# A state-space and mixture-of-experts kernel: routing in 16 VectorE instructions, and the residual x1 summed in PSUM by TensorE

## The chip, the cores and the metric

One NeuronCore of a Trainium2 chip runs the whole program. The metric is the device time of one execution in microseconds; less is better. The engines are TensorE (PE, with its weight loads as PEld), VectorE (DVE), ScalarE (ACT), GpSimd (POOL) and SyncE (SP), which here only issues DMAs. Each runs its own list of instructions in order and waits on semaphores for the others.

## What is computed

x has 16 sequences of 512 tokens with 128 features. Two blocks follow each other, each modulated per sequence by vectors (shift, scale and gate: sa, ca, ga and sb, cb, gb) from a small matmul:

```
ga = (2 * (ga >= 0) - 1) * max(|ga|, 0.25)          # gb alike
h  = layernorm(x) * (1 + ca) + sa
x  = x + ga * ssm(h)            # in_proj, conv + silu, x_proj, softplus, scan, silu(z) gate, out_proj
h  = layernorm(x) * (1 + cb) + sb
x  = x + gb * ffn(h)            # 8 experts, each token goes to its argmax expert alone
scan:  h[t] = exp(dt[t] * A) * h[t-1] + dt[t] * u[t] * B[t];   y[t] = sum over 16 states of h[t] * C[t]
```

The scan runs in fp32 over 256 channels and 16 states for each sequence. Only the first residual sum (called x1 here), its gate ga, and the routing, that is, the row to which each token is sorted by its expert, are touched by the change.

## The kernel before

The 16 sequences are worked in 8 chunks of 2 (`CH_B` = 2, `CT` = 1024 tokens, `TT` = 8 tiles of 128 tokens). A software pipeline runs over them: turn i scans chunk i, prepares chunk i + 1 (layer norm, projections, convolution, softplus), finishes chunk i - 1 (gate, out_proj, x1, second layer norm, logits) and routes chunk i - 2. Turns 2 to 6 are a loop; turns 0, 1 and 7 to 9 are written out, with parts missing. After the turns come the expert matmuls over the sorted tokens.

A turn has 16 steps, one for each half of the channels and pair of states. Work that isn't the scan is hung in between at half steps, by a number: `part` 7 is ahead of scan 7, `part` 7.5 behind it. Step k on the engines:

- `drives(i, k)` (PE, at part k): the input of scan k into `drive`, 16 matmuls for each of the two sequences.
- `exps(i, k)` (ACT, two steps ahead, at part k - 1.5): the decay of scan k, two operations of 1024 elements.
- `scans(i, k)` (DVE, at part k + 0.5): four scan instructions of 512 elements into `h`, a ring of four.
- the product with C (POOL, L597): `h` times `c_rep`. `vector_done` makes POOL wait before some of the products until named DVE operations are over; before product 6 it waits for x1. Between the products of steps 3 to 8 POOL issues the scatters of the routed chunk (`scatter`, L547).
- `sums(i, k - 2)` (PE, at part k + 0.5): transposes of `h` that sum the states in PSUM, `y`.

All other PE results go through two PSUM banks, `side`. `PREPARE`, `SCAN`, `FINISH` and `ROUTE` list the groups (out, xT, conv, ...) with their part; sorted, they take the two banks in turn, and `claim` makes PE wait until the group that had the bank before has been read.

The finish of a chunk: `gate` multiplies y by silu(z) on DVE (part 4); at part 6.5 PE multiplies by w_out with tokens on the partitions (`out0`, `out1`, L1291); at part 7 DVE multiplies by the gate row `mod_bc`, which a DMA brings for every chunk, and adds to x1, which holds x by then (L976, L980). `moments` (L889, L894) takes the statistics of x1 at part 7.5, those of the chunk after next at part 8.5; `shifts` (L907) stands at part 10.5, and ACT writes the normalised h2 at part 11 (L677).

Routing of a chunk on DVE: a one-hot `first` of the expert at part 1; PE counts, with it as the moving operand, the tokens that are earlier in the tile (`rank0`, matrix `earlier`) and all of the tile (`rank1`, matrix of ones). At part 3 a scan over the tiles adds the counts up from `next_row`, and the row of each token is counts - of_tile + in_tile, taken at its expert.

What stands behind the Silu of the preparation matters too: at part 7.5 ACT loads the table of Silu, writes four tiles `u` from the convolution groups (L733) and four `zs` from the z groups, and loads the table of exp again. PE has conv0 at part 7, conv1 at 7.5 (L1227), z at 8 and 8.5.

Of the kernel before, what the change touches and what calls it, by code (L numbers as in the profile page):

```python
# [24 lines left out]
F32 = mybir.dt.float32  # L25
# [6 lines left out]
P = 128  # L32
# [51 lines left out]
FINISH = ([(3.5, f"yT1{b}") for b in range(CH_B)] + [(6.5, f"out{b}") for b in range(CH_B)]  # L84
# [37 lines left out]
def adaln_block(nc, x, cT, wmod, w_inT, w_outT, vecs, w_xT, w_dtT, w_routerT, w_fc, w_projT, out):  # L122
# [4 lines left out]
    mod_rows_d = dram("mod_rows_d", [BATCH, 2 * D], F32)  # L127
# [7 lines left out]
    with ctx:  # L135
# [13 lines left out]
        earlier = sb("earlier", [P, P], BF16)  # L149
# [20 lines left out]
        mod_cols = sb("mod_cols", [P, 4, BATCH], F32)  # L170
# [26 lines left out]
        mod_bc = sb("mod_bc", [P, CH_B, D], F32)  # L197
# [15 lines left out]
        slot_f = sb("slot_f", [P, TT], F32)  # L213
        slot_i = sb("slot_i", [P, TT], I32)
        next_row = sb("next_row", [P, EXPERTS], F32)
# [84 lines left out]
        s_xr, s_modbc = sem("s_xr"), sem("s_modbc")  # L300
# [62 lines left out]
        def reader(name, j, f):  # L363
# [11 lines left out]
            if kind in ("out", "hT", "hR", "logit"):  # L375
                return {"out": s_ga, "hT": s_h2T, "hR": s_h2, "logit": s_logit}[kind], 2 * f + n[0] + 1
# [3 lines left out]
        N_WEIGHTS, N_CONST, LINKS = 10, 21, 15  # L380
# [3 lines left out]
        def _(sp):  # L384
# [12 lines left out]
            sp.wait_ge(s_modrow, 1)  # L397
            sp.dma_start(mod_rows_d.rearrange("b (k d) -> b k d", d=D), mod_out).then_inc(s_modout, 16)
# [27 lines left out]
            def turn(i, scan, prepare, finish, route):  # L426
                f = i - 1
                if finish:
                    if not known(f, 1):
                        sp.wait_ge(s_x1out, 16 * f)  # L430
                        sp.wait_ge(s_used, 16 * f)
                    sp.dma_start(x1[:, :, :], x_v[f]).then_inc(s_xr, 16)
                    sp.dma_start(mod_bc[:, :, :], mod_rows_d[bass.ds(f * CH_B, CH_B), 0:D].partition_broadcast(P)
                                 ).then_inc(s_modbc, 16)
# [6 lines left out]
                if finish:  # L441
# [69 lines left out]
        def _(pool):  # L511
# [972 lines left out]
```

## Time and profile before

| | |
|---|---|
| time, median of 3 runs | 1057.31 us (1057.11 to 1058.0) |
| time of the profiled execution | 1061.31 us |
| its span, first to last instruction | 1059.5 us |
| mean granted clock of PE | 0.836 of full |
| busy: DVE, PE, POOL, ACT | 944.1, 736.5, 677.2, 638.6 us |
| turns 0 to 9 | about 45 to 895 us |
| expert matmuls | about 900 to 1055 us |

Busy times are of the one profiled execution. The matmuls are pipelined and their ends are modelled, so PE's share says less than that of the others. An operation that waits for a port or for memory counts as busy. The granted clock is the share of 2.4 GHz at which PE was let run; 0.5 is its low level, 1.2 GHz.

### The profile page before, as it was taken

The page shows a single profiled execution, that of the slowest core. Times are in us where ns is not written, and L with a number is a line of the kernel's source. Part 1 is how long each engine was busy: PE and PEld are TensorE (multiplying, and loading weights), DVE is VectorE, ACT ScalarE, POOL GpSimd, SP SyncE. Part 2 cuts the span into 40 slices and gives each one's busy share as a digit, 9 for nine tenths or more (in the row PEclk, how much of TensorE's full clock was granted, in tenths as well). Part 3 has the DMA queues.
Part 4 walks back from the last instruction along what each step waited for, and adds up shares of the span by engine and source line. Part 5 has one row for each costly group of instructions (what it writes and reads, how often), then busy time and mean ns, then how long its engine had stood idle before and what let it go on. Part 6 is the DMA issues. An engine that isn't in the chain of part 4 may idle for free.

```text
span 1059.5 us, 25213 instructions
## 1 busy us (share of the span) xinstructions
PE 736.5 (70%) x9124; PEld 638.1 (60%) x9124; DVE 944.1 (89%) x1461; ACT 638.6 (60%) x877; POOL 677.2 (64%) x289
## 2 busy tenths in 40 slices
PE   3457576776867686777776867777656730899995
PEld 1155565565656565665666656666645630899995
DVE  2499999999999999999999999999999954688885
ACT  4778586777686578757775787577634320333431
POOL 1057666765886687669766866786588343256665
PEclk9669879987888798869788887888797865899998
DMA  2400230042124113511340133114201726444542
GB/s 66 161 3 19 82 106 21 3 160 66 44 67 154 46 51 75 161 50 40 89 152 28 53 124 104 36 48 160 66 24 38 223 84 197 118 132 130 138 135 63
DMA packets 79615, 93.17 MB, mean 88 GB/s; under 512 B 8145, under 2 KB 64801, under 8 KB 79521
## 3 DMA queue, kind: packets, MB, share of 16 engines
q1 hardware_dynamic: 73120, 74.44, 23.7%
q0 software_dynamic: 6400, 17.34, 4.5%
q8 instruction: 75, 1.23, 0.5%
q14 instruction: 20, 0.16, 0.0%
HBM read 66.79 MB, written 20.77 MB: 83 GB/s over the span
## 4 chain that ended last, share of the span: by engine, by line
DVE 56%; issue 15%; PE 14%; ACT 4%; DMA 3%; SPq 3%; DVEq 2%; POOL 2%; POOLq 0%; ACTq 0%
DVE h L1067 42%; PE y L1356 3%; PE drive L1417 3%; PE y L1430 3%; DVE stat L889 2%; DVE late_w L900 2%; DVE e_dt L913 2%; ACT decay L658 1%; DMA h<-mod_rows_d 1%; POOL sorted_d L547 1%; DMA decay<-sorted_d 1%; PE drive L1337 1%; DVE dt L918 1%; SPq L475 1%; DVE du_parts L935 1%
## 5 line engine op out<-in xcount | busy, mean ns | idle before, releaser
L597 POOL TENSOR_TENSOR h<-h,c_rep 128x2048 f32<-128x2048 f32 x125 | 510.6, 4085 | 267.3 <-DVE h L1067 85.6
L1067 DVE TENSOR_TENSOR_SCAN h<-decay,drive 128x512 f32<-128x512 f32 x512 | 580.3, 1198 | 11.5 <-PE drive L1337 9.7
L658 ACT ACTIVATE decay<-dt,a_neg 128x1024 f32<-128x1024 bf16 x256 | 279.1, 1143 | 77.7 <-DVE h L1067 77.5
L1356 PE MATMUL y<-ident_f,h 128*128 128x128 f32 x2048 | 319.5, 323 | 1.0 <-DVE h L1073 0.5
L1356 PEld LDWEIGHTS y<-ident_f,h 128*128 128x128 f32 x2048 | 295.7, 171 | 12.8 <-issue 5.7
L1337 PE MATMUL drive<-late_w,duT 64*128 64x64 bf16 x4096 | 109.3, 201 | 194.5 <-DVE h L1067 189.4
L1337 PEld LDWEIGHTS drive<-late_w,duT 64*128 64x128 bf16 x4096 | 81.8, 101 | 237.3 <-DVE h L1067 201.0
L619 POOL DMA_INDIRECT out<-h2T,ids x72 | 88.6, 1231 | 68.8 <-DVE h2T L1167 52.1
L850 ACT ACTIVATE u<-drive 128x512 f32<-128x512 f32 x72 | 43.0, 598 | 85.7 <-PE drive L1417 80.9
L547 POOL DMA_INDIRECT sorted_d<-h,slot_i x64 | 68.3, 1067 | 38.7 <-DMA h<-mod_rows_d 16.0
L1417 PE MATMUL drive<-decay,c_rep 128*128 128x128 f32 x576 | 70.1, 282 | 0.7 <-ACT decay L841 0.7
L1417 PEld LDWEIGHTS drive<-decay,c_rep 128*128 128x128 f32 x576 | 68.5, 199 | 1.1 <-ACT decay L841 1.1
L1430 PE MATMUL y<-c_rep,zs 128*128 128x128 f32 x576 | 67.3, 275 | 0.0
L1430 PEld LDWEIGHTS y<-c_rep,zs 128*128 128x128 f32 x576 | 65.7, 192 | 0.0
L1152 DVE TENSOR_TENSOR zs<-u 128x512 f32<-128x512 f32 x72 | 46.4, 687 | 21.4 <-ACT u L850 20.4
L1142 DVE COPY c_rep<-late_w 128x1024 f32 x72 | 50.6, 702 | 13.1 <-issue 10.7
L706 ACT COPY duT<-side 128x1024 bf16<-128x1024 bf16 x32 | 30.8, 1015 | 27.7 <-PE side L1274 19.5
L900 DVE TENSOR_TENSOR late_w<-ident_pair,bT 128x1024 bf16<-128x1024 bf16 x64 | 41.7, 674 | 1.8 <-ACT bT L752 1.8
L720 ACT ACTIVATE h2T<-side,mod_cols 128x512 bf16<-128x512 f32 x16 | 12.0, 776 | 43.2 <-PE side L1212 43.0
L1227 PE MATMUL side<-xin,conv_diag 128*128 128x512 bf16 x128 | 33.6, 402 | 2.1 <-DVE e_dt L976 1.4
L677 ACT ACTIVATE h<-x,shift,rstd 128x128 f32<-128x128 f32 x64 | 25.5, 482 | 13.6 <-DVE shift L907 8.5
L1274 PE MATMUL side<-ident_b,du_parts 128*128 128x128 bf16 x256 | 24.1, 269 | 13.6 <-ACT v_dt L760 10.3
(149 smaller groups left out, 822.1 us busy)
## 6 DMA issues: line engine op xcount, KB each, us to landing
c_rep<-c_rows_d SPq DMA_DIRECT2D x64, 512.0 KB, 7.2
decay<-sorted_d SPq DMA_DIRECT2D x72, 128.0 KB
decay<-sorted_d SPq DMA_DIRECT2D x72, 64.5 KB
x_sb<-x_in SPq DMA_DIRECT2D x9, 512.0 KB, 4.0
x<-x_in SPq DMA_DIRECT2D x8, 512.0 KB, 6.1
h<-x SPq DMA_DIRECT2D x8, 512.0 KB, 3.9
h<-mod_rows_d SPq DMA_DIRECT2D x16, 256.0 KB, 12.0
late_w<-w_fc_in SPq DMA_DIRECT2D x8, 256.0 KB, 5.9
```

What stands on the lines that cost most here:

```text
L547: pool.indirect_dma_start(out=sorted_d, out_offset=bass.IndirectOffsetOnAxis(ap=slot_i[:, t:t + 1], axis=0), in_=h2[:, t, :], in_offset=No ...
L597: pool.tensor_tensor(hk, hk, c_rep[:, pair, :, :], ALU.mult).then_inc(s_hc, 1)
L619: pool.indirect_dma_start(out=out, out_offset=bass.IndirectOffsetOnAxis(ap=ids[:, n, 2 * pair + t:2 * pair + t + 1], axis=0), in_=expert_y ...
L658: last = act.activation(decay[:, DECAY_SLOT[k], s, :], dt[:, half, :], ACT.Exp, scale=a_neg[:, half, 2 * pair + s:2 * pair + s + 1])
L900: dve.tensor_tensor(diag[:, pair, :, :].rearrange("p k (t s) -> p k t s", s=2), ident_pair[:, :, :].unsqueeze(1).to_broadcast([P, NBLK, BL ...
L1067: last = dve.tensor_tensor_scan(h[:, k % H_RING, s, t0], decay[:, DECAY_SLOT[k], s, t0], pairs[:, :, s], 0.0, ALU.mult, ALU.add)
L1142: dve.tensor_copy(tile_w[:, RING * n + r, :], flat_weights[:, bass.ds(e * (2 * HID), 2 * HID)]).then_inc(s_tw, 1)
L1152: dve.tensor_tensor(act2[:, r, :], relu[:, r, :], relu[:, r, :], ALU.mult).then_inc(s_sq, 1)
L1337: last = pe.matmul(drive[:, b, at:at + 2 * BLK], duT[rows, half, b * BLK_B + n, :], diag[rows, pair, b * BLK_B + n, :], start=True, stop=True)
L1356: last = pe.matmul(y[:, b, q * P:(q + 1) * P], h[:, k % H_RING, s, t0:t0 + P], ident_f[:, :], start=first and q == 0, stop=final and q == ...
L1417: last = pe.matmul(drive[:, r // 2, (r % 2) * HID + c * P:(r % 2) * HID + (c + 1) * P], tile_w[:, RING * n + r, c * P:(c + 1) * P], sorted ...
L1430: last = pe.matmul(y[:, r // 2, (r % 2) * D:(r % 2 + 1) * D], act2[:, r, c * P:(c + 1) * P], tile_w[:, RING * n + r, HID + c * D:HID + (c ...
```

## The change

1. out_proj is turned round: w_out is the stationary operand, the gated y the moving one, four matmuls of 512 columns in place of 16 of 128, at part 5. The result has the features on the partitions, so the gate ga is one number per partition.
2. ACT applies the gate while it copies the result from PSUM to `gated_T` (in the memory of `e_dt`), at part 5, ahead of the casts of xin.
3. PE sums x1 in PSUM: one fp32 matmul of the identity with x (512 columns), then four fp32 transposes of `gated_T` on top, for each sequence: groups `xs0` at part 6.5 and `xs1` at part 7.
4. ACT copies both sums to x1 at part 7. The four DVE operations at part 7, the DMA of `mod_bc` and POOL's wait for x1 are gone.
5. ga is kept as a column (`mod_cols[:, 4]`) and gb as a row, so the clamp of the gates at the start is done on two smaller tiles.
6. Routing at part 3 has six instructions for nine: matrix `not_earlier` (-1 where `earlier` had 0) gives in_tile - of_tile in one count, `carry` adds the row of the chunk before in the same instruction that copies the counts, and the last reduce writes integers.

```diff
-FINISH = ([(3.5, f"yT1{b}") for b in range(CH_B)] + [(6.5, f"out{b}") for b in range(CH_B)]
+FINISH = ([(3.5, f"yT1{b}") for b in range(CH_B)] + [(5, f"out{b}") for b in range(CH_B)]
+          + [(6.5 + b / 2, f"xs{b}") for b in range(CH_B)]
...
@@ SP
-                    sp.dma_start(mod_bc[:, :, :], mod_rows_d[bass.ds(f * CH_B, CH_B), 0:D].partition_broadcast(P)
-                                 ).then_inc(s_modbc, 16)
@@ POOL, vector_done
-                if k == 6 and finish:
-                    pool.wait_ge(s_x1, 2 * i)
@@ ACT, finish_part
+                if k == 5:
+                    act.wait_ge(s_dt, 2 * (f + 1))
+                    for b in range(CH_B):
+                        src, at = take(banks, f"out{b}"), bass.ds(f * CH_B + b, 1)
+                        act.activation(gated_T[:, b * SEQ:(b + 1) * SEQ], src, ACT.Copy, scale=mod_cols[:, 4, at]
+                                       ).then_inc(s_ga, 1)
+                if k == 7:
+                    for b in range(CH_B):
+                        src = take(banks, f"xs{b}").rearrange("p (q d) -> p q d", d=D)
+                        act.copy(x1[:, b * (SEQ // P):(b + 1) * (SEQ // P), :], src).then_inc(s_x1, 1)
@@ DVE, finish_part
-                if k == 7:
-                    dve.wait_ge(s_xr, 16 * (f + 1))
-                    dve.wait_ge(s_modbc, 16 * (f + 1))
-                    for b in range(CH_B):
...
-                        dve.tensor_tensor(gated_out[:, tiles, :], side[:, banks.bank(name), :].rearrange(
-                            "p (q d) -> p q d", d=D), mod_bc[:, b:b + 1, :].to_broadcast([P, SEQ // P, D]), ALU.mult
-                            ).then_inc(s_ga, 1)
-                        dve.wait_ge(s_ga, 2 * f + b + 1)
-                        dve.tensor_tensor(x1[:, tiles, :], x1[:, tiles, :], gated_out[:, tiles, :], ALU.add
-                                          ).then_inc(s_x1, 1)
@@ DVE, route_part
-                    link(c, 10, dve.tensor_copy(counts[:, :, :], of_tile.rearrange("p t e -> p e t")))
-                    link(c, 11, dve.tensor_tensor(counts[:, :, 0], counts[:, :, 0], next_row[:, :], ALU.add))
+                    link(c, 10, dve.tensor_tensor(counts[:, :, :], of_tile.rearrange("p t e -> p e t"), carry[:, :, :],
+                                                 ALU.add))
...
-                    link(c, 13, dve.tensor_tensor(slot_t[:, :, :], counts[:, :, :].rearrange("p e t -> p t e"), of_tile,
-                                                  ALU.subtract))
-                    dve.tensor_tensor(slot_t[:, :, :], slot_t[:, :, :], in_tile, ALU.add).then_inc(s_placed, 1)
+                    dve.tensor_tensor(slot_t[:, :, :], counts[:, :, :].rearrange("p e t -> p t e"), left, ALU.add
+                                      ).then_inc(s_placed, 1)
...
-                    link(c, 15, dve.tensor_reduce(slot_f[:, :], slot_t[:, :, :], AX.X, ALU.add))
-
-                    dve.tensor_copy(slot_i[:, :], slot_f[:, :]).then_inc(s_slot, 1)
+                        dve.tensor_reduce(slot_i[:, :], slot_t[:, :, :], AX.X, ALU.add).then_inc(s_slot, 1)
@@ PE, finish_part
-                if k == 6.5:
+                if k == 5:
                     pe.wait_ge(s_yg, 4 * (f + 1))
                     for b in range(CH_B):
                         dst = claim(banks, f"out{b}", i, i + 1, f)
...
+                        for half in range(HALVES):
+                            last = pe.matmul(dst, w_out[:, half, :], yg[:, parity(f), half, b * SEQ:(b + 1) * SEQ],
+                                             start=half == 0, stop=half == HALVES - 1)
                         done(last, f"out{b}")
+                if k in (6.5, 7):
+                    b = int(2 * (k - 6.5))
+                    dst = claim(banks, f"xs{b}", i, i + 1, f)
+                    pe.wait_ge(s_xr, 16 * (f + 1))
+                    pe.wait_ge(s_ga, 2 * f + b + 1)
+                    pe.matmul(dst, ident_f[:, :], x1[:, b * tiles:(b + 1) * tiles, :].rearrange("p q d -> p (q d)"),
+                              start=True, stop=False)
+                    for q in range(tiles):
+                        t0 = (b * tiles + q) * P
+                        last = pe.matmul(dst[:, q * D:(q + 1) * D], gated_T[:, t0:t0 + P], ident_f[:, :],
+                                         start=False, stop=q == tiles - 1, is_transpose=True)
+                    done(last, f"xs{b}")
```

How PE's list changes in steps 5 to 8, shown for turn 1, which is written out and has the same order as the loop. `drive<-late_w,duT` is a drive, `y<-ident_f,h` the sums, `side<-xin,conv_diag` the convolution, `side<-ident_b,du_parts` the transposes of du. Before:

```order
L1337 MATMUL drive<-late_w,duT 128x64 x32
L1219 MATMUL side<-h2T,w_in 128x512 x2
L1356 MATMUL y<-ident_f,h 128x128 x16
L1219 MATMUL side<-h2T,w_in 128x512 x2
L1337 MATMUL drive<-late_w,duT 128x64 x32
L1274 MATMUL side<-ident_b,du_parts 128x128 x16
L1356 MATMUL y<-ident_f,h 128x128 x16
L1291 MATMUL side<-w_out,zs 128x128 x16
L1337 MATMUL drive<-late_w,duT 128x64 x32
L1227 MATMUL side<-xin,conv_diag 128x512 x8
L1356 MATMUL y<-ident_f,h 128x128 x16
L1227 MATMUL side<-xin,conv_diag 128x512 x8
```

and with the change, from drive 6 on (the x here is x1 while it holds x, e_dt is gated_T):

```order
L1350 MATMUL drive<-late_w,duT 128x64 x32
L1277 MATMUL side<-ident_b,du_parts 128x128 x16
L1369 MATMUL y<-ident_f,h 128x128 x16
L1300 MATMUL side<-x,ident_f 128x512
L1304 MATMUL side<-ident_f,e_dt 128x128 x4
L1350 MATMUL drive<-late_w,duT 128x64 x32
L1300 MATMUL side<-x,ident_f 128x512
L1304 MATMUL side<-ident_f,e_dt 128x128 x4
L1230 MATMUL side<-xin,conv_diag 128x512 x8
L1369 MATMUL y<-ident_f,h 128x128 x16
L1230 MATMUL side<-xin,conv_diag 128x512 x8
```

The first sum stands where out_proj stood, ahead of drive 7; the second stands behind drive 7 and ahead of the convolution. out_proj itself moved ahead of in_proj at step 5.

ACT's list at the same place, from the copies of du (`duT<-side`) to the first u, before:

```order
L706 COPY duT<-side 128x1024 [waits s_const,s_full0,s_drive]
L706 COPY duT<-side 128x1024 [waits s_const,s_full1]
L658 ACTIVATE decay<-dt,a_neg 128x1024 [waits s_dt,s_scan,s_const]
L658 ACTIVATE decay<-dt,a_neg 128x1024
L658 ACTIVATE decay<-dt,a_neg 128x1024 [waits s_scan,s_const]
L658 ACTIVATE decay<-dt,a_neg 128x1024
L733 ACT_TABLE_LOAD [waits s_const,s_full0]
L733 ACTIVATE u<-side,vec 128x512 [waits s_yg]
```

and with the change:

```order
L711 COPY duT<-side 128x1024 [waits s_const,s_full0,s_drive]
L711 COPY duT<-side 128x1024 [waits s_const,s_full1]
L663 ACTIVATE decay<-dt,a_neg 128x1024 [waits s_dt,s_scan,s_const]
L663 ACTIVATE decay<-dt,a_neg 128x1024
L801 COPY x<-side 128x512 [waits s_const,s_full0]
L801 COPY x<-side 128x512 [waits s_const,s_full1]
L663 ACTIVATE decay<-dt,a_neg 128x1024 [waits s_scan,s_const]
L663 ACTIVATE decay<-dt,a_neg 128x1024
L738 ACT_TABLE_LOAD [waits s_const,s_full0]
L738 ACTIVATE u<-side,vec 128x512 [waits s_yg]
```

Two copies of x1, each waiting for its group on PE, now stand between the decay of step 8 and that of step 9.

## Rows read from the trace of the kernel before

**Rows 1.** The page, costliest groups: busy us, mean ns, idle before.

```profile
L1067 DVE TENSOR_TENSOR_SCAN h<-decay,drive 128x512 f32<-128x512 f32 x512 | 580.3, 1198 | 11.5 <-PE drive L1337 9.7
```

**Rows 2.** Busy time and granted clock by stage: two stretches, then turn 5 whole.

```profile
core 0: us, PE busy (x) PEld busy (x) DVE busy (x) ACT busy (x) POOL busy (x), PEclk, DMA share, GB/s
583.10:586.30 3.20, 3.20 (x19) 3.19 (x18) 3.20 (x4) 3.20 (x4) 3.20 (x1) 0.54 0.17 62
586.30:592.00 5.70, 5.58 (x76) 4.08 (x74) 5.32 (x8) 5.09 (x6) 4.05 (x3) 1.00 0.11 37
488.00:589.60 101.60, 73.79 (x987) 63.33 (x986) 98.79 (x147) 72.61 (x98) 73.91 (x24) 0.83 0.24 81
```

**Rows 3.** In order of time, one turn, steps 6 to 8: start, us, engine.

```profile
581.64 0.41 PE L1337 MATMUL drive<-late_w,duT 64*128 64x64 bf16 x16 [1.81 <-DVE h L1067]
582.09 4.55 DVE L1067 TENSOR_TENSOR_SCAN h<-decay,drive 128x512 f32<-128x512 f32 x4
583.10 3.36 PE L1356 MATMUL y<-ident_f,h 128*128 128x128 f32 x16
584.45 4.40 ACT L658 ACTIVATE decay<-dt,a_neg 128x1024 f32<-128x1024 bf16 x4
589.07 1.28 ACT L733 ACT_TABLE_LOAD   x1 [0.21 <-PE side L1227]
589.61 4.55 DVE L1067 TENSOR_TENSOR_SCAN h<-decay,drive 128x512 f32<-128x512 f32 x4
590.37 1.27 ACT L733 ACTIVATE u<-side,vec 128x512 f32 x2
591.64 1.90 PE L1227 MATMUL side<-xin,conv_diag 128*128 128x512 bf16 x8
593.47 0.41 PE L1337 MATMUL drive<-late_w,duT 64*128 64x64 bf16 x16
594.07 1.62 DVE L889 BATCH_NORM_STATS2 stat<-x 128x6 f32<-128x128 f32 x8
596.36 2.30 DVE L1067 TENSOR_TENSOR_SCAN h<-decay,drive 128x512 f32<-128x512 f32 x2
```

**Rows 4.** Groups by line, and one piece of the chain (start, us).

```profile
L976 DVE TENSOR_TENSOR e_dt<-side,mod_bc 128x512 f32<-128x512 f32 x16 | 10.9, 680 | 2.1 <-PE side L1291 2.1
L796 ACT ACTIVATE h2T<-side,mod_cols 128x512 f32<-128x512 f32 x16 | 11.7, 767 | 2.2 <-PE side L1299 2.1
L801 ACT COPY h<-side 128x512 f32<-128x512 f32 x16 | 9.0, 590 | 20.0 <-PE side L1307 20.0
...
1025.28 3.57 PE drive L1417 x32
```

**Rows 5.** Groups by line: the routing's instructions in question.

```profile
L1042 DVE TENSOR_TENSOR counts<-counts,next_row 128x8 f32<-128x8 f32 x8 | 1.4, 174 | 0.3
L1049 DVE TENSOR_TENSOR logits<-logits,side 128x64 f32<-128x64 f32 x8 | 1.8, 221 | 0.3
L1054 DVE CAST slot_i<-slot_f 128x8 int32<-128x8 f32 x8 | 1.4, 172 | 0.3
```

**Rows 6.** In order of time, turn 7, POOL and the shift.

```profile
788.36 1.48 POOL L547 DMA_INDIRECT sorted_d<-h,slot_i  x1 [0.17 <-issue]
790.46 4.05 POOL L597 TENSOR_TENSOR h<-h,c_rep 128x2048 f32<-128x2048 f32 x1 [0.62 <-DVE x L980]
808.86 8.10 POOL L597 TENSOR_TENSOR h<-h,c_rep 128x2048 f32<-128x2048 f32 x2
810.27 6.73 DVE L907 SCALAR_TENSOR_TENSOR shift<-mv,rstd 128x8 f32<-128x8 f32 x1
```

**Rows 7.** In order of time, turn 8.

```profile
853.61 1.89 PE L1291 MATMUL side<-w_out,zs 128*128 128x128 bf16 x16 [0.52 <-DVE zs L965]
860.55 0.17 DVE L907 SCALAR_TENSOR_TENSOR shift<-mv,rstd 128x8 f32<-128x8 f32 x1 [0.61 <-ACT rstd L666]
863.57 5.25 POOL L604 MEMSET h<- 128x6160 f32 x1
865.40 3.45 DVE L991 CAST h<-number 128x8 int32<-128x8 f32 x1 [4.69 <-DMA sorted_d<-h,slot_i]
```

More of the change, by code:

```diff
@@ L212, in adaln_block @@
         counts = sb("counts", [P, EXPERTS, TT], F32)
-        slot_f = sb("slot_f", [P, TT], F32)
         slot_i = sb("slot_i", [P, TT], I32)
-        next_row = sb("next_row", [P, EXPERTS], F32)
+        carry = sb("carry", [P, EXPERTS, TT], F32)
+        next_row = carry[:, :, 0]
         number = sb("number", [P, TT], F32)
@@ L526, in _ @@
                       allow_small_or_imprecise_dtypes=True).then_inc(s_const, 1)
-            for start in (region, next_row):
-                pool.iota(start[:, :], pattern=[[RUN, EXPERTS]], base=0, channel_multiplier=0,
+            pool.memset(carry[:, :, :], 0.0).then_inc(s_const, 1)
+            pool.memset(not_earlier[:, :], -1.0).then_inc(s_const, 1)
+            for start in (region[:, :], ):
+                pool.iota(start, pattern=[[RUN, EXPERTS]], base=0, channel_multiplier=0,
                           allow_small_or_imprecise_dtypes=True).then_inc(s_const, 1)
             pool.memset(same_run[:, :, :], 1.0).then_inc(s_const, 1)
-            pool.wait_ge(s_const, 13)
+            pool.wait_ge(s_const, 14)
+            pool.iota(next_row, pattern=[[RUN, EXPERTS]], base=0, channel_multiplier=0,
+                      allow_small_or_imprecise_dtypes=True).then_inc(s_const, 1)
             pool.affine_select(out=ident_f[:, :], in_=ident_f[:, :], compare_op=ALU.not_equal, fill=1.0, base=0,
@@ L1050, in route_part @@
                     dve.wait_ge(s_placed, c + 1)
-                    link(c, 14, dve.tensor_tensor(slot_t[:, :, :], slot_t[:, :, :], first[:, :, :], ALU.mult))
-                    link(c, 15, dve.tensor_reduce(slot_f[:, :], slot_t[:, :, :], AX.X, ALU.add))
-                    dve.tensor_copy(slot_i[:, :], slot_f[:, :]).then_inc(s_slot, 1)
+                    link(c, 12, dve.tensor_tensor(slot_t[:, :, :], slot_t[:, :, :], first[:, :, :], ALU.mult))
+                    with nc.allow_low_precision(reason="rows are whole numbers below 2 ** 24"):
+                        dve.tensor_reduce(slot_i[:, :], slot_t[:, :, :], AX.X, ALU.add).then_inc(s_slot, 1)
@@ L1180, in _ @@
             pe.wait_ge(s_const, N_CONST)
-            for n, part in enumerate((0, 1, 3, 4)):
+            for n, part in enumerate((0, 1, 3, 4, 2)):
                 pe.matmul(drive[:, 0, n * BATCH:(n + 1) * BATCH], wmod_sb[:, part * D:(part + 1) * D], c_silu[:, :],
                           start=True, stop=True)
-            for n, part in enumerate((2, 5)):
-                last = pe.matmul(drive[0:BATCH, 1, n * D:(n + 1) * D], c_silu[:, :], wmod_sb[:, part * D:(part + 1) * D],
-                                 start=True, stop=True)
-            last.then_inc(s_mod, 1)
+            pe.matmul(drive[0:BATCH, 1, 0:D], c_silu[:, :], wmod_sb[:, 5 * D:6 * D], start=True, stop=True
+                      ).then_inc(s_mod, 1)
             pe.wait_ge(s_convd, HALVES * (TAPS + 1))
-            pe.wait_ge(s_modsb, 5)
+            pe.wait_ge(s_modsb, 6)
             def claim(banks, name, i, j, f):
```

89 lines of the change are left out of this document (43 added, 46 removed).

## The prediction

> **What bounds the kernel now.** I read the page first: its costliest group on VectorE (DVE) is the scans, 512 of them in 580.3 us of the 1059.5 us span, with no more than 11.5 us of idle time ahead of them in all [rows 1]. The table by stage then shows turn 5 of the chunk loop, a turn like turns 2 to 6: DVE is busy for 98.79 of 101.6 us, and ScalarE (ACT), GpSimd (POOL) and TensorE (PE) for about 73 each [rows 2]. So a DVE instruction taken away is worth its time only if what follows it on DVE is ready earlier too. I therefore went to the rows in order of time around steps 6 to 8 of that turn [rows 3]. There E, the end of scan 6, is 582.09 + 4.55 = 586.64. Scan 7 begins at 589.61, after the four operations of the change, and scan 8 at 596.36, that is E + 9.72. Beside DVE runs a second chain that is nearly as long: ACT ends its two decays (4.40 from 584.45), loads the Silu table at 589.07, writes u at 590.37, PE does the second pair of convolutions at 591.64 and only then drive 8 at 593.47. It has 2.9 us in hand before scan 8. That reserve is what the change spends.
>
> **What is removed.** Per turn with a finish stage DVE loses two multiplies of 680 ns [rows 4] and two adds, which fill the rest of the gap from E to scan 7 (2.97 us with a short wait) [rows 3]: 2.74 us without the wait, in eight turns. The routing loses three small instructions: the add of next_row (174 ns), the add of in_tile (221) and the cast to slot_i (172), together 0.57 [rows 5]. Some 0.03 of semaphore gaps goes with them, and the copy that becomes an add with the carry costs hardly more, so I take 0.6 us. The scans behind the routing have their inputs early (the 11.5 us above), so these 0.6 us should pass straight to the time in turns 2 to 7, 3.6 us, and in turn 8, where the routing heads the chain to the scatters, 0.6 more: **4.2 us**. The routing of turn 9 lies beside a DMA of gate rows and gives nothing. The DMA of mod_bc leaves the SP queue, where nobody waits for it. POOL no longer waits for the sum ahead of product 6.
>
> **What is added, and what it delays.** ACT gets four operations per turn: two gatings from PSUM, whose nearest row is the scaled h2T at 767 ns, and two copies of x1, whose nearest row is the copy at 590 ns, 2.7 us in all [rows 4]. ACT has the time over the turn; the question is where they stand.
> At step 5 the gatings stand ahead of the casts of xin. They delay these by some 1.5 us, but drive 6 is bound by the scans: PE idled 1.81 us before its second half [rows 3]. So step 5 should cost nothing; without that slack each us over it would be one on DVE, per turn.
> At steps 6 and 7 PE sums x1. An fp32 matmul is two records of 3.57 / 32 = 0.112 us for 128 columns, so one over 512 columns takes 8 x 0.112 = 0.89; a transpose is one such record, 0.11, four are 0.45: 1.35 us per batch at full clock [rows 4]. The first stands behind sums 4 and ends at about E, in place of the 16 small matmuls. The second stands behind drive 7. From there ACT's queue is serial: the copy of the second sum waits for it, the decay of step 9 stands behind the copy, then the table load, then u. Counted from E:
> drive 7 done 0.45; second sum 1.35 + 0.1 gives 1.9; copy 0.6 gives 2.55; decay 9, half of 4.40, gives 4.8; table load 1.28 gives 6.1; first u, half of 1.27, gives 6.75; eight matmuls of the convolution, 1.90, give 8.7; half of drive 8, 0.41, gives 9.1 [rows 3].
> Scan 8 then begins at E + 9.1 instead of E + 9.72. DVE itself would be ready at E + 4.55 + 2.3 (594.07 to 596.36, its statistics) = E + 6.9, so **about 2.2 of the 2.74 us come back as a new wait for drive 8** (a few tenths of it perhaps already at drive 7). The gain is 0.6 us in each of turns 1 to 6: **3.6 us**. What stands later in the turn (z, decay 10, proj, y_sb) is late by about 2 us on ACT too but has more slack, since steps 8 and 9 have another 2.3 us of statistics between them.
> Turn 7 prepares no chunk, so there is no Silu there and DVE could keep all. But the small shift of step 10.5 sat for 6.73 us under two POOL products that ran back to back [rows 6], against 0.17 in turn 8 [rows 7]. POOL's own chain is what moves that end: it has run without a gap since product 6 at 790.46, and product 6 can begin when the scatter before it ends. That scatter took 1.48 beside DVE's add; without the add I take 0.5 less, so product 6 at 789.5. **Gain 1.0 us.**
> The start has one more matmul group, one more copy on ACT and four more small DVE operations, bounds 0 and 0.6: I take **0.3 us lost**.
> In turn 8 the sum of x1 is a serial chain of engines. At the low clock (the 16 matmuls took 1.89 there [rows 7]) it is gating 0.77, twice 2.7 on PE and copy 0.6, or 6.8 against the 2.75 of DVE: the shift moves from 860.55 to about 864. It is needed when the last scatters have landed, 865.4 - 0.6 = 864.8 [rows 7]. It is hidden, barely, and costs nothing.
>
> **Sum.** 4.2 + 3.6 + 1.0 - 0.3 = 8.5 us. The profiled execution took 1061.31 us for a span of 1059.5, 4 us over the median of 1057.31; taking the difference over to the median gives **1048.8 us**, I say 1049 (-0.8%).
>
> **A rule beside the rows.** The rows show DVE waiting for POOL twice: the shift above, and a cast of 3.45 us that began under POOL's memset of 863.57 [rows 7]. By these rows the late shift of turn 8 would be caught too if it came after the memset's new start at 863.0; see rival four.
> The Trainium skill, page "SBUF — State Buffer", section "SBUF: two separate sides", says that DVE and GpSimd share one pair of ports under an exclusive lock, and that a DVE operation which needs it only for having two SBUF inputs is blocked just by a GpSimd operation that reads SBUF. By that rule a memset would not hold the shift and the sum stays 1049; by the nearest row it would be 1052. No row here shows a two-input operation under a memset.
>
> **Rivals.**
> 1. *Full gain: no new wait.* If the PE sum or the copies are shorter, or DVE's slack is larger than I read, turns 1 to 6 give up to 2.74 each, 16.4 instead of 3.6: 1057.3 - 21.3 = 1036. For it: every engine but DVE is a quarter idle. Against: the chain above, each piece from a row. Half of it gives 1042. A related case is turn 7: if scan 10 ends just before POOL's product 9 starts, the shift slips through and the next catch is DVE's own product of step 11, which gives about 4 us more: 1045. Scan 10 ended at about 810.3, where the shift begins; with 2.4 of the 2.74 kept it ends at 807.9, and product 9 starts at 808.86 - 1.0 = 807.9: nearly even [rows 6].
> 2. *No change.* In this turn the granted clock was 0.54 while sums 4 ran and 1.00 in the next 5.7 us [rows 2]. If the second sum runs at 1.2 GHz it takes 1.35 us more, each of the six turns loses 0.75 instead of gaining 0.6, and 4.9 from the rest cancels it: 1057.
> 3. *Slower.* If PE is at 1.2 GHz through drive 7, second sum, convolution and drive 8, that chain is longer by 0.2 + 1.4 + 1.9 = 3.5 us; each of six turns loses 2.9, and the time is 1057.3 + 17.4 - 4.9 = 1070. It decides from 1.4 us per turn on: (3.6 + 4.9) / 6. For it: sums 4 took 3.36 us for 16 transposes, 0.21 each and not 0.11, and the turn's mean clock is 0.83. Against: in these same microseconds the clock was full, and the change makes PE denser there. Middle of the case: 1064.
> 4. *The shift of turn 8 falls under the memset.* Then it waits to about 868.2 and the normalised h follows 2.8 us later than now, where 0.6 gain was counted: 3.4 more, 1052.
>
> **Chances.** Forecast, 1045 to 1051: 0.33. Rival four, 1051 to 1054: 0.14. Rival one with its half and the turn 7 case, 1034 to 1045: 0.22. Between forecast and rival two, 1053 to 1059.4: 0.16. Slower than that: 0.15. The range reaches from half of rival one to the lower half of rival three: 1040 to 1061, which leaves out about 0.09 on each side. A measurement of this kernel tells 0.2%, 2.1 us, from nothing: under 1055.2 is 0.33 + 0.14 + 0.22 and a part of the fourth case, 0.03, so faster 0.72; same 0.12; slower 0.16.
>
> **What would show it.** In the profile after: scan groups of a middle turn with a wait for PE's drive of about 2 us at step 8 and little at step 7; the turn shorter by 1.2 us; the first u of the conv 2 to 3 us after its place now; the routing block six instructions and 0.6 us shorter; turn 7's shift still long. The prediction is wrong if the wait at step 8 is missing, if in its place drive 6 or drive 7 is late by over 1 us (step 5 or the first sum then cost more than I gave them), or if a DVE operation lies under a POOL product in the middle turns.

## The result, and the profile after

| | before | after |
|---|---|---|
| time, median of 4 runs | 1057.65 us (1057.11 to 1059.43) | 1046.64 us (1045.95 to 1047.53) |
| profiled execution, its span | 1061.31, 1059.5 us | 1046.08, 1044.2 us |
| busy: DVE, PE, POOL, ACT | 944.1, 736.5, 677.2, 638.6 us | 919.9, 740.4, 678.7, 655.4 us |

The ratio is 0.989 (95% interval 0.9877 to 0.9903), which is 1.1% faster; between the medians lie **11.0 us**. Forecast were 8.5 us, 1049, with a range of 1040 to 1061.

DVE lost 24.2 us of work, and less than half of it is in the time. The group of the scans in the page after shows where the larger part of the rest stands; it answers to [rows 1]:

```profile
L1072 DVE TENSOR_TENSOR_SCAN h<-decay,drive 128x512 f32<-128x512 f32 x512 | 580.8, 1200 | 24.4 <-PE drive L1350 21.9
```

The scans wait 12.9 us longer than before, and the waits for the drives in the steady turns are 2.23 us in turn 1 and 2.13 or 2.14 in turns 2 to 6. This is turn 5, in order of time, all engines drawn from the same stretch as [rows 3] (start, us, engine, [idle before <- what ended it]):

```profile
574.61 9.15 DVE L1072 TENSOR_TENSOR_SCAN h<-decay,drive 128x512 f32<-128x512 f32 x8
579.26 0.58 ACT L801 COPY x<-side 128x512 f32<-128x512 f32 x1
579.55 1.13 PE L1300 MATMUL side<-x,ident_f 128*128 128x512 f32 x2
580.51 0.60 PE L1304 MATMUL side<-ident_f,e_dt 128*128 128x128 f32 x4
581.15 0.59 ACT L801 COPY x<-side 128x512 f32<-128x512 f32 x1 [1.30 <-PE side L1304]
581.63 2.19 ACT L663 ACTIVATE decay<-dt,a_neg 128x1024 f32<-128x1024 bf16 x2
583.84 1.28 ACT L738 ACT_TABLE_LOAD   x1
585.13 1.27 ACT L738 ACTIVATE u<-side,vec 128x512 f32 x2
585.88 1.91 PE L1230 MATMUL side<-xin,conv_diag 128*128 128x512 bf16 x8 [1.29 <-ACT u L738]
587.71 0.64 PE L1350 MATMUL drive<-late_w,duT 64*128 64x64 bf16 x32
588.16 4.55 DVE L1072 TENSOR_TENSOR_SCAN h<-decay,drive 128x512 f32<-128x512 f32 x4 [2.13 <-PE drive L1350]
```

E, the end of scan 6, is 574.61 + 4.55 = 579.16; scan 7 follows at once, without a wait. The second sum ends at 581.1 (E + 1.9), the copy stands at the head of ACT's queue, and scan 8 begins at 588.16, E + 9.0.
The granted clock, which was 0.54 under sums 4 of this turn before [rows 2], is full here. The second line is one whole turn of the kernel after:

```profile
core 0: us, PE busy (x) PEld busy (x) DVE busy (x) ACT busy (x) POOL busy (x), PEclk, DMA share, GB/s
577.00:581.20 4.20, 4.15 (x51) 2.63 (x50) 4.15 (x4) 2.90 (x5) 4.01 (x3) 1.00 0.00 0
457.64:557.03 99.39, 74.96 (x987) 62.32 (x986) 95.58 (x140) 74.72 (x102) 73.88 (x24) 0.83 0.25 81
```

To compare turns I take the start of one small DVE instruction, the routing's scan over `counts`. Here it is in turns 2 and 7, first before (L1044) and then after (L1051):

```profile
260.42 0.29 DVE L1044 TENSOR_TENSOR_SCAN counts<-same_run,counts 128x64 f32<-128x64 f32 x1
765.17 0.29 DVE L1044 TENSOR_TENSOR_SCAN counts<-same_run,counts 128x64 f32<-128x64 f32 x1
...
258.80 0.29 DVE L1051 TENSOR_TENSOR_SCAN counts<-same_run,counts 128x64 f32<-128x64 f32 x1
755.92 0.29 DVE L1051 TENSOR_TENSOR_SCAN counts<-same_run,counts 128x64 f32<-128x64 f32 x1
```

A fifth of the distance, the **turn period**, is 100.95 us before and 99.42 after: 1.5 us gained per turn. It is a mean; single turns differ by up to 1.6 us. The other two places of the prediction, turn 7's shift (answers to [rows 6]) and turn 8 (to [rows 7]):

```profile
779.66 4.11 POOL L601 TENSOR_TENSOR h<-h,c_rep 128x2048 f32<-128x2048 f32 x1
797.93 8.28 DVE L926 SCALAR_TENSOR_TENSOR shift<-mv,rstd 128x8 f32<-128x8 f32 x1
798.08 8.09 POOL L601 TENSOR_TENSOR h<-h,c_rep 128x2048 f32<-128x2048 f32 x2
...
850.33 0.17 DVE L926 SCALAR_TENSOR_TENSOR shift<-mv,rstd 128x8 f32<-128x8 f32 x1 [0.61 <-ACT rstd L671]
852.27 5.25 POOL L608 MEMSET h<- 128x6160 f32 x1
854.00 3.56 DVE L997 CAST h<-number 128x8 int32<-128x8 f32 x1 [3.50 <-DMA sorted_d<-h,slot_i]
```

In turn 7 the shift starts 0.15 us ahead of POOL's product 9, and yet it ends only with product 10. In turn 8 the shift comes ahead of the memset and ends before the last scatters have landed; the new chain of x1 is hidden.

### The profile page after: what moved, and what is told of

The parts are those of the page before. It is cut to its first block, busy times and chain, and to the rows that moved or that the text cites. A ratio compares the mean times of both kernels' runs of the same rounds, so it can differ in the third digit from the quotient of the medians.

```text
span 1044.2 us, 25143 instructions
## 1 busy us (share of the span) xinstructions
PE 740.4 (71%) x9124; PEld 631.6 (60%) x9124; DVE 919.9 (88%) x1409; ACT 655.4 (63%) x910; POOL 678.7 (65%) x291
## 4 chain that ended last, share of the span: by engine, by line
DVE 37%; PE 15%; issue 13%; ACT 4%; DMA 3%; SPq 2%; DVEq 2%; POOL 2%; ACTq 0%; POOLq 0%
DVE h L1072 28%; PE y L1443 4%; PE drive L1430 3%; PE y L1369 3%; DVE late_w L919 2%; ACT decay L663 1%; POOL sorted_d L553 1%; DMA h<-mod_rows_d 1%; DVE e_dt L932 1%; DMA decay<-sorted_d 1%; PE drive L1350 1%; PE side L1230 1%; SPq L477 1%; PE side L1418 1%; SPq L483 1%
## 5 line engine op out<-in xcount | busy, mean ns | idle before, releaser
L1369 PE MATMUL y<-ident_f,h 128*128 128x128 f32 x2048 | 311.1, 317 | 4.2 <-POOL h L601 2.8
L1369 PEld LDWEIGHTS y<-ident_f,h 128*128 128x128 f32 x2048 | 287.5, 168 | 13.9 <-issue 3.8
L553 POOL DMA_INDIRECT sorted_d<-h,slot_i x64 | 68.0, 1063 | 35.7 <-DMA h<-mod_rows_d 13.5
L919 DVE TENSOR_TENSOR late_w<-ident_pair,bT 128x1024 bf16<-128x1024 bf16 x64 | 41.8, 678 | 1.8 <-ACT bT L757 1.8
L1230 PE MATMUL side<-xin,conv_diag 128*128 128x512 bf16 x128 | 30.4, 380 | 8.8 <-ACT u L738 8.7
L682 ACT ACTIVATE h<-x,shift,rstd 128x128 f32<-128x128 f32 x64 | 25.5, 481 | 15.7 <-DVE shift L926 12.0
```

Source lines behind the costliest of these rows:

```text
L553: pool.indirect_dma_start(out=sorted_d, out_offset=bass.IndirectOffsetOnAxis(ap=slot_i[:, t:t + 1], axis=0), in_=h2[:, t, :], in_offset=No ...
L919: dve.tensor_tensor(diag[:, pair, :, :].rearrange("p k (t s) -> p k t s", s=2), ident_pair[:, :, :].unsqueeze(1).to_broadcast([P, NBLK, BL ...
L1369: last = pe.matmul(y[:, b, q * P:(q + 1) * P], h[:, k % H_RING, s, t0:t0 + P], ident_f[:, :], start=first and q == 0, stop=final and q == ...
```

## The experiments

Each kernel is the kernel after with one edit, unless it is said otherwise. The ratio is to the kernel before, timed on the same chip in the same session. Period, wait for the drive of step 8 and shift of step 10.5 are read from each profile for turns 2 to 6 as above.

| | time, us | ratio, interval | period | wait, step 8 | shift |
|---|---|---|---|---|---|
| before | 1057.65 | 1 | 100.95 | none | 0.52 |
| after | 1046.64 | 0.989 (0.9877 to 0.9903) | 99.42 | 2.13 | 0.21 |
| after, again | 1048.36 | 0.9906 (0.9889 to 0.9923) | 99.42 | 2.13 | 0.22 |
| routing only | 1055.92 | 0.9952 (0.9936 to 0.9969) | 100.11 | none | 0.50 |
| x1 only | 1055.78 | 0.995 (0.993 to 0.9969) | 100.26 | 2.13 | 0.22 |
| POOL waits for x1 | 1048.57 | 0.9891 (0.987 to 0.9913) | 100.03 | 2.13 | 0.70 |
| drive of step 8 first | 1043.83 | 0.9829 (0.9808 to 0.9849) | 98.85 | none | 1.99 |
| turn 7 gated | 1046.1 | 0.9885 (0.9867 to 0.9902) | 99.43 | 2.13 | 0.22 |
| drive first, scatters early | 1043.42 | 0.985 (0.9831 to 0.9869) | 98.86 | none | 0.21 |
| copy behind decay 9 | 1045.24 | 0.9865 (0.9848 to 0.9883) | 98.87 | 1.33 | 0.55 |
| both sums ahead of drive 7 | 1042.84 | 0.9847 (0.9833 to 0.986) | 99.01 | none | 0.68 |
| before, drive of step 8 first | 1055.83 | 0.9965 (0.9951 to 0.9978) | 100.95 | none | 0.50 |
| three edits together | 1034.18 | 0.9758 (0.9739 to 0.9777) | 98.26 | none | 0.7 to 0.9 |

> The kernel after, unchanged, beside the next ones on the same chip, so that their ratios can be set against its ratio of the same session: 0.9896 if the session changes nothing.

The kernel after has 0.989 and 0.9906 in two sessions, so between kernels of different sessions a difference of under 0.2% says nothing. Its period is the same to 0.01 us.

**The parts apart.** The routing alone on the kernel before, then x1 alone:

```diff
-link(c, 11, dve.tensor_tensor(counts[:, :, 0], counts[:, :, 0], next_row[:, :], ALU.add))
+link(c, 10, dve.tensor_tensor(counts[:, :, :], of_tile.rearrange("p t e -> p e t"), carry[:, :, :], ALU.add))
```

> The kernel before with the routing part alone (16 instructions, the carry, the negated matrix of ones); x1 is still summed on VectorE. My theory: every turn with a routing stage ahead of scans gets 0.6 us shorter on VectorE and nothing behind it was waiting, 4.2 us in all, so the ratio to the kernel before is 0.996 (about 1053.4 against 1057.6). Rival: the 0.6 us are given back at the next instruction that needs a tile of POOL or a drive of PE, ratio 1.000.

> The kernel after with the old routing; x1 is summed by TensorE. My theory: the two parts add, so of the 11.0 us this one keeps 6.8 (1050.8, ratio 0.9936). Rival one: the terms on record are right for x1 as well (4.3 us, 1053.3, ratio 0.996) and the surplus came from both parts together, which would show as a turn that is 0.7 us shorter and not 1.1. Rival two: the routing carries more than 0.6 per turn; then this kernel lies above 1052.

They gave 0.48% and 0.5%, 5.1 and 5.3 us of 1060.8, together about the whole: the parts add. The time of x1 alone does not decide between my 0.9936 and its rivals, as its interval, 0.993 to 0.9969, holds them all. The periods do: x1 alone makes a turn 0.69 us shorter, the sign of rival one, and not 1.1; the routing alone makes it 0.84 shorter, which is rival two. As the two make up the whole 1.53, the surplus does not come from both together. The routing itself is worth a little more than I had it: from its first instruction to the scan behind it there are 2.21 us before (563.54 to 565.75) and 1.49 in the kernel after (556.78 to 558.27), 0.72 and not 0.6.

**POOL's wait.**

```diff
+if k == 6 and finish:
+    pool.wait_ge(s_x1, 2 * i)
```

> The kernel after, and POOL waits for the sum of x1 again ahead of its product 6, as it did in the kernel before. In the profile after the second copy of x1 ends 0.8 us after product 6 begins. My theory: the surplus of 0.3 to 0.4 us per turn over the forecast is this wait that POOL lost: the small shift of step 10.5 goes back from 0.21 to 0.5 us or more in turns 2 to 6, and turn 7 loses about 1 us: ratio to before 0.991 to 0.993, 1048 to 1050. Rival: POOL's wait played no part, 1046.6, ratio 0.9896.

Half of it came as expected: product 6 starts 1.0 us late, the shift of turns 2 to 6 goes from 0.21 to 0.70, the period from 99.42 to 100.03. From scan 10 to scan 11 there are 0.45 us more; the other 0.16 are a wait of 0.65 us for a drive, which in this profile one more turn has. So the surplus over the forecast is partly POOL's wait. Turn 7 went the other way: POOL's later products let the shift slip through, and DVE was held at the next places, a drive and its own product, which took 4.32 and not 2.29 us:

```profile
802.07 0.14 DVE L928 SCALAR_TENSOR_TENSOR shift<-mv,rstd 128x8 f32<-128x8 f32 x1
804.28 4.55 DVE L1074 TENSOR_TENSOR_SCAN h<-decay,drive 128x512 f32<-128x512 f32 x4 [2.08 <-PE drive L1352]
808.87 4.32 DVE L1080 TENSOR_TENSOR h<-h,c_rep 128x2048 f32<-128x2048 f32 x1
```

From the scan over `counts` to the number cast turn 7 took 53.3 us and not 57.0. What turns 2 to 6 had lost (3 us) was regained there, and the time says no difference (0.9891, where I expected 0.991 to 0.993).

**The drive of step 8 first.** TensorE's queue is changed in two numbers:

```diff
-if k in (7, 7.5):
-    half = int(2 * (k - 7))
+if k in (7, 8):
+    half = int(k - 7)
```

> The kernel after with one change on TensorE's queue: the second pair of convolutions, which waits for the first u of ACT, is issued behind the drive of step 8 and not ahead of it. My theory: the drive of step 8 needs nothing of the x1 chain, it only stands behind the convolutions, so the 2.13 us wait of six turns goes: up to 12.8 us, of which I expect 9 to 12, since z and the projection come later by some 0.4 us: 1034.5 to 1037.6, ratio to before 0.978 to 0.981. Rival: ACT's queue (two copies, decay, table load) is the limit of the turn as a whole; then the wait only moves to step 9 or 10 and the time stays within 3 us of 1046.6, ratio 0.987 to 0.990.

The wait is gone in all six turns: the drive needed nothing of the x1 chain, it stood behind the convolutions that wait for u. Of the 9 to 12 us that I expected some 6 to 8 came (by the ratios of the kernel after in two sessions). By the profiles turn 1, in which POOL has no scatters, gave 1.9 us; in turns 2 to 6 the period fell by 0.57 us only, not 2.1; and 2.0 us came in turn 0, which sums no x1 (below). Here is turn 5, DVE and POOL around scan 10; `late_w` at L919 is the "build" of an operand of a later drive:

```profile
597.29 1.99 DVE L926 SCALAR_TENSOR_TENSOR shift<-mv,rstd 128x8 f32<-128x8 f32 x2
599.21 1.28 DVE L919 TENSOR_TENSOR late_w<-ident_pair,bT 128x1024 bf16<-128x1024 bf16 x2
...
595.09 4.08 POOL L601 TENSOR_TENSOR h<-h,c_rep 128x2048 f32<-128x2048 f32 x1
```

The shift of 128x8 elements, 0.2 us of work, ends with POOL's product 9 (595.09 + 4.08 = 599.17). Of 2.13 us 1.78 (1.99 for 0.21) came back at a place that had been free.

**The same edit on the kernel before.**

> The kernel before with the same edit of TensorE's queue that took the wait away in the kernel after: the second pair of convolutions behind the drive of step 8. My theory: in the kernel before there was no wait for that drive in a middle turn, so there is nothing to gain: ratio 0.998 to 1.002. Rival: the order of TensorE's queue is worth 6 to 7 us by itself, whatever is done with x1: ratio 0.993 to 0.994.

The period did not move (100.95 twice): in turns 2 to 6 there was nothing to gain, so there the edit pays only because the new chain stands in front of the drive. The kernel is 0.35% faster all the same (interval 0.9951 to 0.9978), which lies between my theory and the rival. Part of it is in turn 0, which I had not looked at. It has no DVE work of a finish, and its scan 8 did wait in the kernel before, as it does in the kernel after (1.86 us). With the edit that wait is gone and turn 0 is 2.2 us shorter (from its first scan to that of turn 1); turn 1 is 1.2 longer in this profile. The line is of the kernel before:

```profile
97.84 4.55 DVE L1067 TENSOR_TENSOR_SCAN h<-decay,drive 128x512 f32<-128x512 f32 x4 [2.28 <-PE drive L1337]
```

**The place of the second sum, and of its copy.**

```diff
-+ [(6.5 + b / 2, f"xs{b}") for b in range(CH_B)]
++ [(6.5, f"xs{b}") for b in range(CH_B)]
```

> The kernel after with both sums of x1 ahead of the drive of step 7, so not issued behind it. My theory: the drive of step 7 comes 1.55 us later (one sum), but ACT gets its second copy 0.8 us earlier and with it everything up to the convolutions and the drive of step 8; scan 7 waits 1.4 us, scan 8 starts at E + 8.3 or 8.4 in place of E + 9.0, so the place behind the drive is worth nothing: 0.3 to 0.7 us per turn less, 1042.5 to 1045, ratio 0.986 to 0.9885. Rival: a late drive of step 7 adds to the wait for the drive of step 8; then each of seven turns loses 1.4 us, 1056, ratio 0.9985.

The second was ACT's copy of xs1 at part 7.5, behind the decay of step 9, with the sums as in the kernel after:

> The kernel after with ACT's second copy of x1 issued behind the decay of step 9, not ahead of it; TensorE's order stays. In the profile after ACT idled 1.30 us for the second sum ahead of that copy. My theory: the decay fills this idle time, the first u starts 1.2 us earlier and the wait for the drive of step 8 falls from 2.13 to about 0.9 us; but VectorE that is earlier finds POOL still in product 9, so the small shift takes 0.9 to 1.1 us more in turns 2 to 6: net 0.2 to 0.4 us per turn, 1.2 in turn 1: 1043.5 to 1045.5, ratio 0.986 to 0.9885. Rival: the queue of ACT is not what the drive waits for; then the wait stays 2.1 us and the time 1046.6.

With both sums ahead, in turn 5, scan 7 waits and scan 8 does not:

```profile
578.24 4.55 DVE L1072 TENSOR_TENSOR_SCAN h<-decay,drive 128x512 f32<-128x512 f32 x4 [1.35 <-PE drive L1349]
582.71 1.62 DVE L908 BATCH_NORM_STATS2 stat<-x 128x6 f32<-128x128 f32 x8
584.43 0.64 DVE L913 BATCH_NORM_AGGREGATE mv<-stat 128x2 f32<-128x6 f32 x8
584.99 4.52 DVE L1072 TENSOR_TENSOR_SCAN h<-decay,drive 128x512 f32<-128x512 f32 x4
```

E is 576.89 and scan 8 begins at E + 8.1, not E + 9.0. So the place behind the drive of step 7, a part of the change, costs 0.9 us at scan 8; without it 0.4 are gained in the period, and the rest goes into a shift of 0.68. My theory held, and the ratio came out a little below its range. The copy behind the decay takes 0.8 us off the wait (0.4 less than expected) and gives 0.55 in the period.

**POOL and the shift.** Scatters behind steps 2, 3, 3, 4, 5, 6, 7, 8, on top of the drive first:

> The kernel with the drive of step 8 first, whose small shift in turns 2 to 6 grew from 0.21 to 2.0 us, and with the scatters of POOL one place earlier: behind steps 2, 3, 3, 4, 5, 6, 7, 8 in place of 3, 4, 5, 6, 7, 7, 8, 8. In its profile POOL idles 1.0 us ahead of product 3 and 1.0 ahead of product 4 and then runs without a gap to the end of product 9, 1.9 us after scan 10. My theory: most of what the drive of step 8 gave went into this wait for POOL; with two scatters in the gaps product 9 ends about 2 us earlier and the shift goes back to 0.2 to 0.5 us: 1.5 to 1.8 us in five turns, 7.5 to 9 us in all less than the kernel with the drive first alone (ratio 0.9829): 0.9745 to 0.976, 1031 to 1033. Rival: the scatters delay products 3 and 4 and through them a build of VectorE or the sums, and the gain is under 3 us: 0.980 or above.

The shift is 0.21 us as meant, and yet the period is 98.86, with 98.85 before this edit: the rival held. The 1.8 us won at the shift went to two other places. In turns 2, 3, 4, 6 and 7 the build of step 5.5 is caught, under product 4, which the two scatters had put back; the lines are of turn 4. And behind scan 12 a DVE operation waits 0.36 us for ACT (at 510.80, for `l_dt`), which makes the turn 0.45 us longer and is no matter of POOL's products.

```profile
470.38 2.46 DVE L919 TENSOR_TENSOR late_w<-ident_pair,bT 128x1024 bf16<-128x1024 bf16 x1
...
468.19 4.09 POOL L601 TENSOR_TENSOR h<-h,c_rep 128x2048 f32<-128x2048 f32 x1
```

Then turn 7 alone, on the kernel after:

```diff
+if k == 9 and isinstance(i, int) and i == CHUNKS - 1:
+    pool.wait_ge(s_shift2, CHUNKS - 1)
+if k == 10 and isinstance(i, int) and i == CHUNKS - 1:
+    pool.wait_ge(s_last_hc, 1)
```

> The kernel after with two waits of POOL in turn 7 alone: product 9 waits for the small shift of step 10.5, product 10 for VectorE's own product of step 11. In the profile after the shift took 8.28 us from 797.93, products 9 and 10 started at 798.08. My theory: the shift was asked for 0.15 us before product 9 and lost; with the waits it takes 0.2 us, scan 11 starts at 798.1 and VectorE's product 11 at 802.7 finds POOL idle, so all of 8 us stay: the end of the chunk loop 7 to 8 us earlier, 1039 to 1040, ratio 0.982 to 0.983. Rival one: VectorE is held later in the same turn instead (a drive, a decay, a sum that product 9 now delays), 1043 to 1046. Rival two: the wait of the shift is not POOL's doing but a wait for the rstd of ACT; then it stays long and the time is 1046.6.

The shift took 0.14 us, so rival two is out, and VectorE was held later in the turn, as rival one has it; the time, 1046.1, is at the upper end of that rival, 0.2% below the kernel after of the same session. Scan 11 waited 1.62 us for its drive, at a low granted clock (0.69 from 797 to 808), and 0.05 us after product 10 had been let go came a one-input instruction on 128x8 elements:

```profile
801.39 4.55 DVE L1076 TENSOR_TENSOR_SCAN h<-decay,drive 128x512 f32<-128x512 f32 x4 [1.62 <-PE drive L1354]
808.46 4.05 DVE L1003 TENSOR_SCALAR number<-number 128x8 f32<-128x8 f32 x1
...
808.41 4.07 POOL L605 TENSOR_TENSOR h<-h,c_rep 128x2048 f32<-128x2048 f32 x1 [4.43 <-DVE h L1082]
```

**All together:** the drive first, scatters behind 2, 3, 4, 4, 5, 6, 7, 8, and product 10 of turn 7 behind that last instruction.

> Three edits on the kernel after: the drive of step 8 ahead of the second convolutions; scatters behind steps 2, 3, 4, 4, 5, 6, 7, 8; in turn 7 product 9 waits for the small shift and product 10 for VectorE's last write of the row numbers (with product 10 behind VectorE's product 11 that write had been caught for 4.05 us). My theory: VectorE is held by POOL wherever one of its operations between SBUF tiles meets a POOL product. With one scatter less behind product 4 the shift of turns 2 to 6 waits 0.6 and not 1.8 us and the build of step 5.5 is free, 1.2 us in each of five turns; in turn 7 the 8.28 us go and 1.6 come back as a wait for a drive: 1043 - 1 - 6 - 6 = 1030 to 1033, ratio 0.974 to 0.976. Rival: each wait for POOL that is taken away comes back at another such operation, and the time stays at that of the kernel with the drive first, ratio 0.983.

```profile
788.90 0.14 DVE L930 SCALAR_TENSOR_TENSOR shift<-mv,rstd 128x8 f32<-128x8 f32 x1
790.41 4.55 DVE L1076 TENSOR_TENSOR_SCAN h<-decay,drive 128x512 f32<-128x512 f32 x4 [1.36 <-PE drive L1354]
797.21 0.17 DVE L1001 CAST h<-number 128x8 int32<-128x8 f32 x1
797.48 0.17 DVE L1003 TENSOR_SCALAR number<-number 128x8 f32<-128x8 f32 x1
```

By the ratio my theory held; the rival's 0.983 did not occur. The two parts were not the size I gave them. The period is 98.26, 0.6 us below that of the drive first and not 1.2: the distance from scan 10 to scan 11 did fall by 1.2, but the build still loses 0.5 us in three turns, and three turns (one with the drive first alone) wait 0.5 to 0.65 us for a drive behind scan 13. In turn 7 the stretch from the scan over `counts` to the number cast is 51.0 us (746.23 to 797.21) and was 57.0 (755.92 to 812.91). The cast comes 15.7 us earlier than in the kernel after. With a ratio of 0.9758 this is **2.4% faster than before**, and by the ratios 1.3 to 1.5% faster than the kernel after, which was not timed in the same session: the version that beats both.

**The memset.** POOL's memset of turn 8 ahead of the last four scatters:

> The kernel after with POOL's memset of turn 8 (5.25 us) issued ahead of the last four scatters, so that it runs from about 847.2 to 852.4 and the small shift of turn 8, asked for at about 850.3, falls into its middle. This is for one row, not for the time. My theory from the row nearest to it (a cast of 3.56 us under the memset, a shift of 8.28 us under two products of POOL): the shift waits for the end of the memset, 1.5 to 2.5 us in place of 0.17. Rival, the rule of the Trainium skill, page "SBUF — State Buffer", section "SBUF: two separate sides", by which an operation that needs the port pair for its two SBUF inputs is blocked only by a POOL operation that reads SBUF: the shift takes 0.17 us. Either way four scatters land 5.3 us later and the normalised h with them, so the time is 1048 to 1053.

```profile
849.05 5.25 POOL L604 MEMSET h<- 128x6160 f32 x1
...
850.95 0.64 DVE L914 BATCH_NORM_AGGREGATE mv<-stat 128x2 f32<-128x6 f32 x8
852.20 0.17 DVE L927 SCALAR_TENSOR_TENSOR shift<-mv,rstd 128x8 f32<-128x8 f32 x1 [0.61 <-ACT rstd L672]
860.97 0.17 DVE L998 CAST h<-number 128x8 int32<-128x8 f32 x1 [8.60 <-DMA sorted_d<-h,slot_i]
```

The shift starts in the second half of the memset (849.05 to 854.30) and takes 0.17 us. My theory from the nearest row falls, and its rival holds. The cast, which now stands behind the memset, takes 0.17 too, not 3.56. The time, 1052.77 us at 0.994 (0.9926 to 0.9955), is that of the later scatters.

## Why the prediction was right, and where not

- **The chain from E to scan 8** was right piece by piece: second sum done at E + 1.9 (forecast 1.9), copy begun at E + 2.0 and decay at 2.5 (2.55), table load over at 6.0 (6.1), second convolutions over at 8.6 (8.7), scan 8 at E + 9.0 (9.1). The wait is 2.13 us (2.2), none of it at drive 7. That the wait is this chain's is shown by three runs: it goes with the drive first, it shrinks by 0.8 us with the copy behind the decay, and the kernel before has none in turns 2 to 6 with either order.
- **The turn** gained 1.53 us, forecast 1.2. The mean distances between the starts of scans in turns 2 to 6 show where:

| from | before | after | gained | forecast |
|---|---|---|---|---|
| scan 2 to 3 (routing) | 7.85 | 7.13 | 0.72 | 0.6 |
| scan 6 to 8 (x1) | 14.08 | 13.56 | 0.52 | 0.6 |
| scan 10 to 11 (shift) | 6.09 | 5.82 | 0.27 | 0 |
| the other twelve | 72.97 | 72.96 | 0.01 | 0 |

- **The term that was mis-sized** is this gain per turn, and the larger part of the surplus is the release of POOL, which I had listed without a price: product 9 ended 0.3 us after DVE asked for the shift before (0.52 us long in five turns), now ahead of it (0.21). Giving POOL its wait back costs 0.45 us at that place. The routing gave 0.12 more than its three instructions.
- **The x1 term came out near by some luck.** The forecast took E + 9.72 from turn 5. In that turn a wait of 0.31 us stood ahead of DVE's four operations, and turns 2 and 4 were like it; turns 3 and 6 had none, scan 8 began there at E + 9.3, and x1 gained only 0.3. In turn 1 it gained 0.2. The 2.74 us of work shorten the way from scan 6 to scan 7 by only 2.5 in these two turns.
- **The parts.** The routing alone gains 0.84 per turn, 0.71 of it at its own place and the rest spread over other steps, 0.03 us or less at each. x1 alone gains 0.69: 0.53 and 0.27, less 0.11 for a drive that one more turn waits for.
- **Turn 7** gained 1.55 us from the scan over `counts` to scan 11 (51.75 before, 50.2 after), forecast 1.0 and 0.6 of routing, for the reason given: product 6 starts as soon as the scatter ahead of it is over, which now takes 1.01 and not 1.48. The condition of the other case, scan 10 over before product 9 starts, was met (798.01 and 798.08), and still the shift did not slip through: here the prediction's rule failed. Where the shift did slip, with POOL's wait given back, DVE's product was caught, as the prediction says, and turn 7 was 3.7 us shorter (it had 4).
- **Turn 8 and step 5** cost nothing, as forecast. The serial chain of x1 ran at a granted clock of 1.00 (843 to 848), not at the low one, and took 4.3 us from the first gating to the end of the second copy (843.01 to 847.30), not 6.8, so the shift was 3.5 us ahead of the landing, not 0.8. Rival four did not occur, and its mechanism falls with the memset's run: under it the shift took 0.17 us. The Trainium skill, page "SBUF — State Buffer", section "SBUF: two separate sides", says that an operation which needs the ports for its two SBUF inputs is blocked only by a GpSimd operation that reads SBUF; the trace agrees, and the nearest row had misled me.
- **Rivals two and three** did not occur: the clock was full through the second sum and the convolutions in turn 5, and scan 8 follows scan 7 by 8.96 or 8.97 us in all of turns 2 to 6.
- **The sum.** At the number cast of turn 8 DVE is 11.4 us ahead (865.40 and 854.00): 1.6 by turn 2, 5 x 1.53 = 7.65 in five periods, 1.55 in turn 7, 0.6 in turn 8. Forecast were 0.3 (0.6 in turn 1, less 0.3 at the start), 6.0, 1.6 and 0.6. The failed size is the period (+1.65, above). Of the first 1.6, 1.4 are there before turn 0, at a shift that begins at 35.69 before and 34.29 after, and that lies between 34.2 and 35.7 in the profiles of all these kernels without an order; so I don't count them to the change, and whether the start lost 0.3 us can't be seen. The other 0.2 are near the 0.3, but not for the reason given: turn 0 is 0.26 us shorter, turn 1 is 0.25 longer, and 0.2 lie in turn 2 ahead of the scan over `counts`. Without the 1.4 the change is worth 10.0 us up to the cast, where 8.5 were forecast.
- **Behind the routing** the lead grows from 11.4 to 15.3 us at the end of the span. From the scan over `counts` of turn 9 on, the profiled runs took 175.4 to 181.5 us, the kernel before among the longest, and the timed medians, 11.0 apart, don't show this part. What sets it was not followed.

## What to carry to other kernels

Before a wait is charged to the work that feeds it, look at what stands between them in the waiting queue: here drive 8 needed nothing of the new chain. And when an engine that is busy for 97% of a turn gets lighter, expect that the next engine that shares a resource with it takes the gain back at the first instruction that meets it: of 2.1 us per turn 1.8 came back so, and each cure moved most of the catch to the next such instruction until both queues were set out together. Read a turn by the distance between fixed instructions, and in more than one turn: the turn from which the gap was read had a wait that two of the four others did not have.

## What the runs showed of the hardware

- Under a product of POOL (two SBUF inputs, 4.08 us) DVE operations with two SBUF inputs waited for its end: shift 128x8 (0.2 of work, up to 8.28 us under two products back to back), build 128x1024 (0.67, then 2.46), product 128x2048 (2.29, then 4.32). One with a single fp32 input did too (128x8 times a constant, 0.17, then 4.05). The scans, which read one operand from PSUM, ran at 1.2 us each beside all of it.
- Under POOL's memset, which reads nothing, a two-input operation took 0.17 us in the one turn tried, while a cast from fp32 to int32 took 3.45 and 3.56.
- A DVE operation that starts a moment ahead of POOL may still be held: in six profiles the shift of turn 7 started 0.12 to 0.16 us ahead of product 9 and ended with product 10, 8.2 to 8.3 us later; when it started 0.84 us ahead (POOL waits for x1) it took 0.14. Its start is stamped 0.08 us before the end of the scan ahead of it, so how far it was really ahead is not shown.
- POOL's scatter instruction took 1.01 us beside scans alone and 1.50 to 1.54 beside a build, a DVE operation with two SBUF inputs, in turns 2 to 7 of the kernel after.
